# A Mamba-2 style mixer beside an 8-expert FFN on eight cores: projection and gate work interleaved with the scan, the causal mask moved from TensorE to VectorE

## The chip, the cores and the metric

The kernel runs on the 8 cores of one Trainium2 chip, each with its own copy of the program and no exchange between them. A time is the device time of the slowest core in microseconds (us). TensorE (PE) has two clock levels, 1.2 and 2.4 GHz; a granted clock of 0.50 in the profile is the lower one, 1.00 the upper.

## What is computed

```python
xn = layernorm(x)                                  # x: (4, 2048, 2048)
# mixer: 64 heads of 64, state 128, chunks of 256 tokens
gate, hbc, dt = split(xn @ in_proj_w + in_proj_b)  # 4096 | 4352 | 64 columns
hs, Bm, Cm = split(silu(causal_conv4(hbc)))
dt = softplus(dt + dt_bias);  A_cum = cumsum(-exp(A_log) * dt)     # in the chunk
M  = (Cm @ Bm.T) * exp(A_cum[l] - A_cum[s]) * dt[s]  for s <= l, else 0   # per head
y  = M @ hs + exp(A_cum) * (Cm @ state) + D * hs
state = exp(A_cum[-1]) * state + (Bm * decay).T @ (hs * dt)
mixer = rmsnorm(y * silu(gate)) * norm_weight @ out_proj_w + out_proj_b
# FFN: top 2 of 8 experts by softmax weight, all experts computed for all tokens
ffn = sum_e weight_e * ((silu(xn @ w1[e]) * (xn @ w3[e])) @ w2[e])
out = x + mixer + ffn
```

## The kernel before

A core has 1024 tokens of one sequence. Since the scan's state comes from the tokens ahead of them, it also runs the first 1024 tokens of the sequence (the halo, masked out by `sb_hm` on cores that need none). The program is written for five engines by `Prog`: each helper (`mm` L279, `tr`, `tt`, `ts`, `stt`, `act`, `cp`, `dma`) appends one instruction to its engine's list together with the semaphore waits that its read and write keys ask for. Nothing is reordered afterwards: an engine runs its instructions in the order in which the Python code emits them, and an instruction that waits holds up all that stand behind it on that engine. Every line of a helper is one line in the profile (L281 all matmuls, L289 `tt`, L294 `ts`, L300 `stt`, L305 `act`, L309 copies), so the operands tell the groups apart.

The stages, in order of time:

- `emit_ln` (L348): layer norm and transposition of 2 x 8 blocks of 128 tokens, then the router.
- `scanprep` (L476), once per pair of chunks (512 tokens): 34 tiles of 128 columns and one tile for `dt`. A tile is 16 matmuls of 512 columns into bank 0 or 1, a ScalarE copy with bias into `proj_c`, on VectorE two copies of 3 columns, a multiplication and three `stt` (the convolution), then two ScalarE Silu into the arena (`hs_slot`). Weights come by GpSimd's DMA queue into `wab`, two buffers of two tiles.
- `scancore` (L541), once per chunk: an introduction (cumulative sum, Exp, transpositions, the matrix `gt_sb`), then eight groups `g` (L590) of eight heads. A group transposes `hs` (8 matmuls), copies it to `hsTM`, scales it into `hsW` by 16 small VectorE operations, casts the state to `s16g`, runs its heads, and then updates the state `S` by 16 matmuls, one more, and two VectorE operations. The heads (L615) run only with `out=True`, that is not in the halo.
- `epilogue` (L685), once per chunk of the core's own tokens: 32 tiles `ft` of 16 matmuls of 256 columns, ScalarE Silu, VectorE multiplication into `y`, ScalarE Square, and a matmul that sums the squares into bank 4; then Sqrt, reciprocal and 32 `stt` that put the normed result into the arena.
- output projection (4 chunks), FFN (8 experts), and the final addition.

In the part that the change touches the order is: `scanprep` halo pair 0, `scancore` halo chunks 0 and 1 (h0, h1 below), the same for pair 1 (h2, h3), then `scanprep` m0, `scancore` m0, `epilogue` 0, `scancore` m1, `epilogue` 1, `scanprep` of the second pair, `scancore` m2, `epilogue` 2, `scancore` m3, `epilogue` 3.

One head before is: two f32 matmuls that spread row `h` of `acum` over 128 partitions, each followed by a matmul of `diagn_b` with `lstr_b` that adds -1e30 above the diagonal (bank 2 or 3); a matmul for `ea16` (bank 4 or 5); two Exp, two `stt` into `mth`; Identity of `ea16` and its product `cmsc`; three matmuls into `ybank`; for every second head one `stt` into `y_tile`. `mth`, `ea_s`, `cmsc` and the banks are double, by the parity of the head:

```python
mm(psf(bb)[..], id64fs[:, h:h+1].to_broadcast(..), acum, ..)   # twice, with
mm(psf(bb)[..], diagn_b, lstr_b[..], ..)                       # the mask each
act(erh[sb_i], psf(bb)[..], AF.Exp, bias=negacumT[..])
stt(mth[..], erh[sb_i], dtT[..], gt_sb[..], ALU.mult, ALU.mult)
```

Of the kernel before, what the change touches and what calls it, by code (L numbers as in the profile page):

```python
# [12 lines left out]
F32 = mybir.dt.float32  # L13
# [5 lines left out]
D = 2048  # L19
# [138 lines left out]
def build_nc():  # L158
# [31 lines left out]
    diagneg = din("diagneg", (128, 128))  # L190
    lstrict = din("lstrict", (128, 2 * LC))
# [25 lines left out]
    diagn_b = sbt("diagn_b", (128, 128), BF16)  # L217
    lstr_b = sbt("lstr_b", (128, 2 * LC), BF16)
# [12 lines left out]
    badt_comb = sbt("badt_comb", (64, 1), F32)  # L231
# [104 lines left out]
    tt(badt_comb.ap(), sb_badt.ap(), sb_dtb.ap(), ALU.add,  # L336
       reads=("sb_badt", "sb_dtb"), writes=("badtc",))
# [10 lines left out]
    def emit_ln(x_hbm, xout, xkey):  # L348
        for i in range(8):
            buf = ln_a if i % 2 == 0 else ln_b  # L350
            lq = ln_q[:, (i % 2) * 1024:(i % 2) * 1024 + D] if False else ln_q
            bk = f"lnbuf{i % 2}"
            so = (i % 2) * 4
            dma("sync", buf, x_hbm[i * 128:(i + 1) * 128, :], writes=(bk,))
            pr.op("vector", lambda e, b=buf, so=so: e.reduce_sum(  # L355
                stat.ap()[:, so:so + 1], b, axis=AX.X, negate=True),
                reads=(bk,), writes=(f"st0{so}",))
            ts(stat.ap()[:, so:so + 1], stat.ap()[:, so:so + 1], 1.0 / D, None,
               ALU.mult, reads=(), writes=(f"st0{so}",))
# [83 lines left out]
    s16g_ = SC.bf16(512)
    hsTM_ = SC.bf16(1024)
    hsW_ = SC.bf16(1024)
    _prh_off = SC.top
    prh = [SC.f32(LC) for _ in range(2)]
    erh = [SC.f32(LC) for _ in range(2)]
    mth = [SC.bf16(LC) for _ in range(4)]
    ea_s = [SC.bf16(LC) for _ in range(2)]  # L450
    cmsc = [SC.bf16(LC) for _ in range(2)]
    sgroll = [mth[2], mth[3]]
    sqroll = [sc_t.ap().bitcast(BF16)[:, 2 * (_prh_off + i * LC):][:, 0:LC]
              for i in range(2)]
    rst_row_ap = SC.f32(LC, parts=1)
    rst16_ap = SC.bf16(LC, parts=1)

    class _A:
        def __init__(self, ap_):
            self._ap = ap_  # L460
        def ap(self):
            return self._ap
    acum, ea16, wsc, dtc, abt = _A(acum_), _A(ea16_), _A(wsc_), _A(dtc_), _A(abt_)
    negacumT, dtT, wscT, bmTM = _A(negacumT_), _A(dtT_), _A(wscT_), _A(bmTM_)
    exal, rowd, gt_sb, s16g = _A(exal_[:, 0:1]), _A(rowd_), _A(gt_), _A(s16g_)
    rst_row, rst16 = _A(rst_row_ap), _A(rst16_ap)
    hsTM_t, hsW_t = _A(hsTM_), _A(hsW_)
    bmcm_t, dtb_t = _A(bmcm_ap), _A(dtb_ap)

    def y_tile(ft):  # L470
        return yreg[:, ft * 256:(ft + 1) * 256]

    def sg_tile(i):
        return sgroll[i % 2]

    def scanprep(region, pair, xsrc, XK):  # L476
# [491 lines left out]
```

How the kernel before makes its waits and increments, by code:

```python
                def runner(e, eng=eng):  # L118
                    for item in self.items[eng]:
                        if item[0] == "op":
                            _, fn, incname, n = item
                            inst = fn(e)
                            if incname is not None:
                                inst.then_inc(self.sems[incname], n)
                        else:
                            _, s, v = item
                            e.wait_ge(self.sems[s], v)
```

## Time and profile before

| what | us |
|---|---|
| median of the 2 runs shown | 11097.01 (10894.69 to 11299.33) |
| the profiled execution | 10433.91 |
| its span, core 2 (the slowest) | 10432.4 |
| spans of the eight cores | 10291.9 to 10432.4 |
| stretch of the trace from the first `scanprep` to the last `epilogue` | 236 to 3748 |

All numbers of the trace are of core 2 in the profiled execution. A row of a group of instructions gives line, engine, operation, out<-in with shapes, count, then busy us and mean ns of one, then the engine's idle time ahead of them and what ended it. A row of a timeline gives start, duration, engine, line, operation, and in brackets the idle time before it and what ended it; rows of one kind that follow each other are merged.

### The profile page before, as it was taken

Reading aid. Unit: us, or ns where it says so; the run is one execution under the profiler, and the core shown is the slowest. Engines: PE = TensorE matmul, PEld = TensorE weight load, DVE = VectorE, ACT = ScalarE, POOL = GpSimd, SP = SyncE. Lnnn points to the kernel's source line nnn. Section 1 sums busy time; section 2 is a strip of 40 time slices with the busy share of each in tenths; the row PEclk is TensorE's granted clock in tenths of the full one; section 3 lists DMA queues with packets and bytes.
Section 4 is the critical chain, followed back from the end, with each engine's and each line's share of the span. In section 5 each row is a group of like instructions: output and inputs, shape, how many; then the busy total and the mean of one; then the engine's idle time right before and its main releaser. Section 6 shows DMA issues by size and latency. Waiting matters only on the chain.

```text
span 10432.4 us, 99886 instructions; the slowest of 8 cores (10291.9 to 10432.4 us)
## 1 busy us (share of the span) xinstructions
PE 8230.7 (79%) x35284; PEld 3764.2 (36%) x35820; DVE 2735.2 (26%) x5806; ACT 975.6 (9%) x2083; POOL 622.5 (6%) x1174
## 2 busy tenths in 40 slices
PE   1553776766766655599899899999999999999996
PEld 1222333332332333344334334434443444443342
DVE  5555431315313200011221221122122112212213
ACT  1111211112111100000000000000000000000000
POOL 0000000000000001100000000000000000000000
PEclk9776655557555577899999999999999999998886
DMA  2331203034030156544343333434333343333332
GB/s 76 70 59 32 50 1 65 1 59 75 1 59 7 31 96 110 103 70 77 60 78 65 65 71 70 78 60 79 65 68 70 73 81 57 73 65 65 65 65 81
DMA packets 175118, 650.02 MB, mean 62 GB/s; under 512 B 21040, under 2 KB 21424, under 8 KB 170544
## 3 DMA queue, kind: packets, MB, share of 16 engines
q0 software_dynamic: 168416, 609.55, 32.7%
q1 hardware_dynamic: 6224, 34.05, 1.0%
q8 instruction: 306, 5.01, 0.2%
q14 instruction: 172, 1.41, 0.1%
HBM read 1244.61 MB, written 8.39 MB: 120 GB/s over the span
## 4 chain that ended last, share of the span: by engine, by line
PE 70%; DMA 10%; DVE 9%; issue 6%; ACT 3%; DVEq 0%; POOL 0%; ACTq 0%; SPq 0%; POOLq 0%; another core or an unknown queue 0%
PE psb L281 70%; DMA sc_t<-wo_t 4%; DMA sc_t<-w_n 3%; DVE sc_t L294 3%; ACT sc_t L305 3%; DMA sc_t<-wa_t 2%; DVE sc_t L300 2%; DVE sc_t L289 1%; DVE sc_t L309 1%; DMA sc_t<-x_main 1%; DVEq L127 0%; DVE arena_t L300 0%; DVE stat L355 0%; POOL sc_t L270 0%; PE psb L285 0%
## 5 line engine op out<-in xcount | busy, mean ns | idle before, releaser
L281 PE MATMUL psb<-xn_t,sc_t 128*128 128x512 bf16 (+2 forms) x19202 | 4318.9, 386 | 189.2 <-DMA sc_t<-wa_t 44.8
L281 PE MATMUL psb<-sc_t 128*128 128x512 bf16 (+2 forms) x10926 | 2491.3, 384 | 1059.2 <-DVE sc_t L300 390.8
L281 PEld LDWEIGHTS psb<-xn_t,sc_t 128*128 128x128 bf16 (+1 forms) x19552 | 1981.0, 103 | 2501.0 <-issue 592.0
L281 PEld LDWEIGHTS psb<-sc_t 128*128 128x128 bf16 (+1 forms) x11112 | 1085.5, 105 | 2466.5 <-issue 1531.6
L289 DVE TENSOR_TENSOR sc_t<-psb,sc_t 128x512 bf16<-128x512 f32 x512 | 354.2, 692 | 3158.5 <-PE psb L281 3130.5
L289 DVE TENSOR_TENSOR arena_t<-arena_t,psb 128x512 f32<-128x512 f32 x1024 | 703.9, 687 | 1512.3 <-PE psb L281 1459.0
L305 ACT ACTIVATE sc_t<-psb 128x512 bf16<-128x512 f32 (+1 forms) x768 | 404.2, 526 | 5458.0 <-PE psb L281 5305.7
L281 PE MATMUL psb<-sc_t,id64fs 64*128 64x256 f32 x1024 | 622.5, 710 | 32.7 <-DVE sc_t L309 32.6
L281 PE MATMUL psb<-arena_t,sc_t 128*128 128x256 bf16 x2048 | 346.7, 341 | 281.6 <-DMA sc_t<-wo_t 260.9
L270 POOL DMA_DIRECT2D sc_t<-w_t x512 | 271.0, 532 | 3836.4 <-PE psb L281 2434.8
L289 DVE TENSOR_TENSOR sc_t<-sc_t 128x256 bf16<-128x256 bf16 (+3 forms) x652 | 310.9, 477 | 689.4 <-ACT sc_t L305 662.6
L300 DVE SCALAR_TENSOR_TENSOR sc_t<-sc_t 128x256 bf16<-128x256 f32 x512 | 226.1, 482 | 866.8 <-ACT sc_t L305 866.4
L281 PEld LDWEIGHTS psb<-arena_t,sc_t 128*128 128x128 bf16 x2048 | 236.2, 120 | 392.1 <-issue 325.7
L305 ACT ACTIVATE sc_t<-psb,sc_t 128x256 f32<-128x256 f32 x512 | 215.8, 472 | 1306.0 <-PE psb L281 1099.1
L300 DVE SCALAR_TENSOR_TENSOR sc_t<-sc_t,convw 128x512 f32<-128x512 f32 x408 | 306.5, 751 | 42.9 <-DVE sc_t L300 0.5
L281 PEld LDWEIGHTS psb<-sc_t,id64fs 64*128 64x128 f32 x1024 | 255.5, 309 | 149.7 <-issue 149.7
L294 DVE TENSOR_SCALAR sc_t<-sc_t 128x64 bf16<-128x64 bf16 (+1 forms) x1028 | 250.5, 244 | 124.1 <-ACT sc_t L305 9.9
L281 PE MATMUL psb<-sc_t,onescb 128*1 128x256 bf16 x128 | 42.0, 328 | 258.0 <-ACT sc_t L305 258.0
L270 POOL DMA_DIRECT2D sc_t<-w_n x256 | 135.6, 559 | 1642.6 <-PE psb L281 1641.8
L270 POOL DMA_DIRECT2D sc_t<-wb_t x128 | 67.8, 530 | 2305.7 <-PE psb L281 1957.7
L281 PE MATMUL psb<-lstr_b,diagn_b 128*128 128x256 bf16 x512 | 201.9, 394 | 0.0
L294 DVE TENSOR_SCALAR arena_t<-psb,sb_bo 128x256 f32<-128x256 f32 x64 | 25.4, 474 | 596.7 <-PE psb L281 596.7
(83 smaller groups left out, 1677.4 us busy)
## 6 DMA issues: line engine op xcount, KB each, us to landing
sc_t<-w_t POOLq DMA_DIRECT2D x512, 512.0 KB, 6.3
sc_t<-w_n POOLq DMA_DIRECT2D x256, 512.0 KB, 15.0
sc_t<-wa_t POOLq DMA_DIRECT2D x136, 512.0 KB, 5.3
sc_t<-wb_t POOLq DMA_DIRECT2D x128, 512.0 KB, 5.1
sc_t<-wo_t POOLq DMA_DIRECT2D x128, 512.0 KB, 6.0
sc_t<-x_main SPq DMA_DIRECT2D x16, 1024.0 KB, 6.9
sc_t<-x_halo SPq DMA_DIRECT2D x8, 1024.0 KB, 6.0
o_out<-sc_t SPq DMA_DIRECT2D x8, 1024.0 KB, 4.8
```

The source lines that it names most:

```text
L270: pr.items[q].append(("op", lambda e, d=dst, s=src: e.dma_start(out=d, in_=s), semname, 16))
L281: e.matmul(o, l, r, start=a, stop=b),
L289: return pr.op(eng, lambda e, o=out, x=a, y=b, k=opk: e.tensor_tensor(o, x, y, op=k), reads=reads, writes=writes)
L294: return pr.op(eng, lambda e, o=out, x=a, s=s1: e.tensor_scalar(o, x, s, None, op0=op0), reads=reads, writes=writes)
L300: return pr.op("vector", lambda e, o=out, x=a, s=s1, y=b: e.scalar_tensor_tensor(o, x, s, y, op0=op0, op1=op1), reads=reads, writes=writes)
L305: e.activation(o, i, f, bias=b, scale=s, accum_out=a),
L309: return pr.op(eng, lambda e, o=out, i=in_: e.tensor_copy(o, i), reads=reads, writes=writes)
```

## The change

- `scanprep` and `epilogue` become generators (`prep_gen`, `epi_gen`) that emit one tile at a time. `scancore` gets a list of such generators and calls `pump` at fixed points: 2 tiles after the first transpositions, 2 after `gt_sb`, and in each group one after `s16g`, one after each head, and one at the group's end (three there in the halo, which has no heads).
- Halo: `scanprep` pair 1 is pumped in h0 and h1, `scanprep` m0 in h2 and h3. Own tokens: the second `scanprep` is pumped in m0, `epilogue` 0 in m1, `epilogue` 1 in m2, `epilogue` 2 in m3; `epilogue` 3 follows alone. An unfinished list carries over or is drained.
- Banks 6 and 7 now belong to the pumped tiles. The head's banks are 3 and 4 (`acum` in the first half, `ea16` in the second), `y` has bank 5 alone, `hs` is transposed into bank 2 alone and copied by one operation of 1024 columns. `mth`, `ea_s`, `cmsc` are single.
- The mask is no longer two matmuls but two VectorE additions of `mks_t` into `prh` ahead of each Exp. `acum` is spread once per head, not twice.
- The bias of a projection tile is added by VectorE, not ScalarE; `dt`'s two biases are two operations. `y` becomes bf16 in two halves by the parity of the chunk. The sums of squares go to the tile's own bank and are added up by VectorE in `stats_row`. `emit_ln` uses one set of statistics, not two.

```diff
+    def prep_gen(region, pair, xsrc, XK, par):
...
-            bi = cti % 2
+            bi = 6 + cti % 2
...
-                act(proj_c[bi][:, 3:515], psf(bi, 512), AF.Identity,
-                    bias=sb_ba.ap()[:, cti:cti + 1],
-                    reads=(f"ps{bi}", "sb_ba"), writes=(pk,))
+                ts(pjc[:, 3:515], psf(bi, 512), sb_ba.ap()[:, cti:cti + 1], None,
+                   ALU.add, reads=(f"ps{bi}", "sb_ba"), writes=(pk,))
...
+            yield
+    def epi_gen(c, par):
...
+            act(sgroll[ft % 2], psf(gb, 256), AF.Silu, bias=sb_bg.ap()[:, ft:ft + 1],
+                reads=(f"ps{gb}", "sb_bg"), writes=exw)
+            tt(y_tile(c, ft), y_tile(c, ft), sgroll[ft % 2], ALU.mult,
+               reads=(yk(c, ft), f"sg{ft % 2}"), writes=(yk(c, ft),))
...
+            act(sqroll[ft % 2], y_tile(c, ft), AF.Square,
+                reads=(yk(c, ft),), writes=sqw)
+            mm(psb[gb].ap()[0:1, 256:512], onescb.ap(), sqroll[ft % 2], True, True,
+               reads=(f"sq{ft % 2}", "onescb"), writes=(f"ps{gb}",))
...
+                tt(stats_row, stats_row, psb[gb].ap()[0:1, 256:512], ALU.add,
+                   reads=(f"ps{gb}",), writes=("strow",))
+            yield
...
+    def pump(fillers, n=1):
+        for _ in range(n):
+            while fillers:
+                try:
+                    next(fillers[0])
+                    break
+                except StopIteration:
+                    fillers.pop(0)
+            else:
+                return
...
             cp(s16g, S[:, g * 512:(g + 1) * 512], reads=("S",), writes=("s16g",))
+            pump(fillers, 1)
...
-                    for sb_i in range(2):
-                        mm(psf(bb)[:, sb_i * 256:(sb_i + 1) * 256],
-                           id64fs.ap()[:, h:h + 1].to_broadcast([64, 128]),
-                           acum.ap(), sb_i == 0, False, reads=("id64fs", "acum"),
-                           writes=(f"ps{bb}",), inc=False)
-                        mm(psf(bb)[:, sb_i * 256:(sb_i + 1) * 256],
-                           diagn_b.ap(),
-                           lstr_b.ap()[:, sb_i * 256:(sb_i + 1) * 256],
-                           False, sb_i == 1, reads=("diagn", "lstr"),
-                           writes=(f"ps{bb}",), inc=(sb_i == 1))
+                    bb = 3 + (h % 2)
+                    mm(psf(bb)[:, 0:256], id64fs.ap()[:, h:h + 1].to_broadcast([64, 128]),
+                       acum, True, False, reads=("id64fs", "acum"),
+                       writes=(f"ps{bb}",), inc=False)
+                    mm(psf(bb)[:, 256:512], id64b.ap()[:, h:h + 1].to_broadcast([64, 128]),
+                       ea16, False, True, reads=("id64b", "ea16"),
+                       writes=(f"ps{bb}",))
                     for sb_i in range(2):
+                        tt(prh[sb_i], psf(bb)[:, 0:256],
+                           mks_t.ap()[:, sb_i * 256:(sb_i + 1) * 256], ALU.add,
+                           reads=(f"ps{bb}", "mks"), writes=(f"prh{sb_i}",))
+                        act(erh[sb_i], prh[sb_i], AF.Exp,
+                            bias=negacumT[:, sb_i * 64 + h:][:, 0:1],
+                            reads=(f"prh{sb_i}", "negacumT"), writes=(f"erh{sb_i}",))
+                        stt(mth[sb_i], erh[sb_i], ...
...
+                    pump(fillers, 1)
...
+            pump(fillers, 1 if out else 3)
...
+        fl = [prep_gen("m", 1, xn, XN, 1)]
+            scancore(0, 0, True, 0, fl)
+                fl.append(epi_gen(0, 0))
+            scancore(1, 1, True, 0, fl)
```

How the instructions move is seen at three places. In the rows `sc_t` is the scratch memory (weights, `acum`, `mth` and the rest), `xn_t` the normed tokens, `arena_t` the arena, `psb` PSUM. The first is TensorE between two heads of chunk m0. Before, a head is two pairs of `id64fs` and `diagn_b`, one `id64b`, and three matmuls into `y`:

```order
L281 MATMUL psb<-sc_t 64x256 x3
L281 MATMUL psb<-sc_t,id64fs 128x256
L281 MATMUL psb<-lstr_b,diagn_b 128x256
L281 MATMUL psb<-sc_t,id64fs 128x256
L281 MATMUL psb<-lstr_b,diagn_b 128x256
L281 MATMUL psb<-sc_t,id64b 128x256
L281 MATMUL psb<-sc_t 64x256 x3
```

Of the changed kernel, the same place; the 16 matmuls from `xn_t` are one tile of the second `scanprep`:

```order
L276 MATMUL psb<-sc_t 64x256 x3
L276 MATMUL psb<-xn_t,sc_t 128x512 x16
L276 MATMUL psb<-sc_t,id64fs 128x256
L276 MATMUL psb<-sc_t,id64b 128x256
L276 MATMUL psb<-sc_t 64x256 x3
L276 MATMUL psb<-xn_t,sc_t 128x512 x16
```

The tile stands behind the three matmuls into `y` of one head and ahead of the first matmul of the next.

The second place is VectorE there. Before, two heads and the `stt` into `y_tile` (the row with `arena_t`):

```order
L300 SCALAR_TENSOR_TENSOR sc_t<-sc_t 128x256 x2
L289 TENSOR_TENSOR sc_t<-sc_t 128x256
L300 SCALAR_TENSOR_TENSOR sc_t<-sc_t 128x256 x2
L289 TENSOR_TENSOR sc_t<-sc_t 128x256
L300 SCALAR_TENSOR_TENSOR sc_t<-arena_t,sb_dexp,psb 128x256
```

Of the changed kernel, from the last product (`cmsc`) of one head to the `stt` into `y_tile`; the rows with `sb_ba`, `prev_t` (`prev3_t`) and `convw` are the tile, those with `mks_t` the mask:

```order
L284 TENSOR_TENSOR sc_t<-sc_t 128x256
L289 TENSOR_SCALAR sc_t<-psb,sb_ba 128x512
L304 COPY sc_t<-prev_t 128x3
L304 COPY prev_t<-sc_t 128x3
L289 TENSOR_SCALAR sc_t<-sc_t,convw 128x512
L295 SCALAR_TENSOR_TENSOR sc_t<-sc_t,convw 128x512 x3
L284 TENSOR_TENSOR sc_t<-psb,mks_t 128x256
L295 SCALAR_TENSOR_TENSOR sc_t<-sc_t 128x256
L284 TENSOR_TENSOR sc_t<-psb,mks_t 128x256
L295 SCALAR_TENSOR_TENSOR sc_t<-sc_t 128x256
L284 TENSOR_TENSOR sc_t<-sc_t 128x256
L295 SCALAR_TENSOR_TENSOR sc_t<-arena_t,sb_dexp,psb 128x256
```

The tile's whole convolution stands between the products of one head and the mask of the next; within a head, the second mask now stands behind the first `stt`.

The third place is ScalarE in chunk m1, where tiles of `epilogue` 0 are pumped. Before, the heads (two Exp, one Identity) end, and then the tiles of the epilogue begin (the row with `sb_bg` is Silu, the row under it Square):

```order
L305 ACTIVATE sc_t<-psb,sc_t 128x256 x2
L305 ACTIVATE sc_t<-psb 128x256
L305 ACTIVATE sc_t<-psb,sb_bg 128x256
L305 ACTIVATE sc_t<-sc_t 128x256
L305 ACTIVATE sc_t<-psb,sb_bg 128x256
L305 ACTIVATE sc_t<-sc_t 128x256
```

Of the changed kernel (x3 is one Square and the two Exp of the next head, the row under it the Identity):

```order
L300 ACTIVATE sc_t<-psb,sb_bg 128x256
L300 ACTIVATE sc_t<-sc_t 128x256 x3
L300 ACTIVATE sc_t<-psb 128x256
L300 ACTIVATE sc_t<-psb,sb_bg 128x256
L300 ACTIVATE sc_t<-sc_t 128x256 x3
L300 ACTIVATE sc_t<-psb 128x256
```

Silu and Exp now take turns at every head that has a tile behind it.

## Rows read from the trace of the kernel before

**Rows 1.** Windows of four stages: us, busy us of PE, PEld, DVE, ACT, POOL, clock, DMA, GB/s.

```profile
443.00:618.00 175.00, 47.11 (x430) 31.56 (x432) 106.93 (x354) 1.82 (x6) 0.53 (x1) 0.50 0.03 6
...
1173.00:1577.00 404.00, 292.82 (x851) 123.59 (x851) 138.30 (x402) 72.34 (x195) 0.54 (x1) 0.50 0.02 3
1577.00:1769.00 192.00, 111.31 (x545) 68.92 (x545) 27.48 (x65) 31.59 (x67) 16.88 (x32) 0.62 0.51 88
2369.00:2554.00 185.00, 127.22 (x502) 53.21 (x512) 102.23 (x205) 49.57 (x107) 18.30 (x33) 0.86 0.53 94
```

**Rows 2.** Timeline of one head in chunk m0.

```profile
1303.69 1.22 PE L281 MATMUL psb<-sc_t,id64fs 64*128 64x256 f32 x2
...
1304.84 0.40 PE L281 MATMUL psb<-lstr_b,diagn_b 128*128 128x256 bf16 x1
...
1306.32 0.39 PE L281 MATMUL psb<-lstr_b,diagn_b 128*128 128x256 bf16 x1
...
1306.64 0.39 PE L281 MATMUL psb<-sc_t,id64b 64*128 64x256 bf16 x1
1306.92 0.84 ACT L305 ACTIVATE sc_t<-psb,sc_t 128x256 f32<-128x256 f32 x2 [4.33 <-PE psb L281]
1307.57 0.88 DVE L300 SCALAR_TENSOR_TENSOR sc_t<-sc_t 128x256 bf16<-128x256 f32 x2 [3.22 <-ACT sc_t L305]
...
1308.20 1.00 PE L281 MATMUL psb<-sc_t 128*64 128x256 bf16 x3 [1.16 <-DVE sc_t L300]
1308.37 0.29 DVE L289 TENSOR_TENSOR sc_t<-sc_t 128x256 bf16<-128x256 bf16 x1
...
1309.14 1.21 PE L281 MATMUL psb<-sc_t,id64fs 64*128 64x256 f32 x2
```

**Rows 3.** Timeline from the last head of one group to the first of the next.

```profile
1225.35 1.86 PE L281 MATMUL psb<-sc_t 128*64 128x256 bf16 x19 [1.27 <-DVE sc_t L300]
...
1229.25 0.95 DVE L309 COPY sc_t<-psb 128x512 bf16<-128x512 bf16 x2
...
1236.04 0.87 DVE L300 SCALAR_TENSOR_TENSOR sc_t<-sc_t 128x256 bf16<-128x256 f32 x2
1236.67 1.00 PE L281 MATMUL psb<-sc_t 128*64 128x256 bf16 x3 [3.54 <-DVE sc_t L300]
```

**Rows 4.** Groups of instructions, whole span, shapes apart: the nearest to the new ones.

```profile
L289 DVE TENSOR_TENSOR sc_t<-sc_t,psb 128x512 f32<-128x512 f32 x128 | 88.0, 687 | 91.4 <-PE psb L281 84.4 <-DVE sc_t L289 0.5
...
L289 DVE TENSOR_TENSOR sc_t<-sc_t 128x256 f32<-128x256 f32 x128 | 54.4, 425 | 641.3 <-ACT sc_t L305 641.3
...
L305 ACT ACT_TABLE_LOAD x22 | 28.2, 1283 | 774.0 <-DMA sc_t<-w_t 671.2 <-PE psb L281 40.3 <-DVE sc_t L548 33.2
```

**Rows 5.** Timeline of projection tiles in a `scanprep`.

```profile
691.24 0.17 DVE L309 COPY sc_t<-prev_t 128x3 f32<-128x3 f32 x1 [1.49 <-ACT sc_t L305]
...
694.73 0.72 ACT L305 ACTIVATE arena_t<-sc_t 128x256 bf16<-128x256 f32 x2 [3.59 <-DVE sc_t L300]
...
699.62 0.72 ACT L305 ACTIVATE arena_t<-sc_t 128x256 bf16<-128x256 f32 x2 [3.59 <-DVE sc_t L300]
...
701.74 12.50 PE L281 MATMUL psb<-sc_t 128*128 128x512 bf16 x48 [5.91 <-DMA sc_t<-wa_t]
```

**Rows 6.** Timeline of epilogue tiles: the first of `epilogue` 0, and a later one.

```profile
1577.10 3.57 PE L281 MATMUL psb<-xn_t,sc_t 128*128 128x256 bf16 x16 [2.11 <-DVE sc_t L289]
1580.75 1.28 ACT L305 ACT_TABLE_LOAD   x1 [8.42 <-PE psb L281]
...
1583.71 0.37 PE L281 MATMUL psb<-sc_t,onescb 128*1 128x256 bf16 x1 [3.03 <-ACT sc_t L305]
...
1644.29 3.43 PE L281 MATMUL psb<-xn_t,sc_t 128*128 128x256 bf16 x16
...
1649.69 0.27 PE L281 MATMUL psb<-sc_t,onescb 128*1 128x256 bf16 x1 [1.97 <-ACT sc_t L305]
```

**Rows 7.** Timeline of ScalarE where chunk m1 begins.

```profile
1770.92 1.28 ACT L305 ACT_TABLE_LOAD   x1 [16.61 <-DVE sc_t L548]
1772.21 0.91 ACT L305 ACTIVATE sc_t<-sc_t 64x256 bf16<-64x256 f32 x3
```

More of the change, by code:

```diff
@@ L443, in build_nc @@
[L443 to L446, printed above, removed]
+    sgroll = [cacc_b[0].bitcast(BF16)[:, i * 256:(i + 1) * 256] for i in range(2)]
+    sqroll = [cacc_b[0].bitcast(BF16)[:, 512 + i * 256:512 + (i + 1) * 256]
+              for i in range(2)]
+    stats_row = cacc_b[1][0:1, 0:256]
+    rst_row = cacc_b[1][0:1, 256:512]
+    rst16 = cacc_b[1].bitcast(BF16)[0:1, 0:256]
+    S = SC.f32(INTER)
+    bmcm = [SC.bf16(1024) for _ in range(2)]
+    dtb = [SC.f32(512, parts=64) for _ in range(2)]
@@ L447, in build_nc @@
+    acum = SC.f32(LC, parts=64)
+    ea16 = SC.bf16(LC, parts=64)
+    wsc = SC.f32(LC, parts=64)
+    abt = SC.f32(LC, parts=64)
+    negacumT = SC.f32(128)
+    dtT = SC.f32(128)
+    wscT = SC.f32(128)
+    bmTM = SC.bf16(256)
+    exal = SC.bf16(2, parts=64)[:, 0:1]
+    rowd = SC.bf16(64, parts=1)
+    gt_sb = SC.f32(2 * LC)
+    s16g = SC.bf16(512)
+    hsTM = SC.bf16(1024)
+    hsW = SC.bf16(1024)
     prh = [SC.f32(LC) for _ in range(2)]
     erh = [SC.f32(LC) for _ in range(2)]
-    mth = [SC.bf16(LC) for _ in range(4)]
@@ L450, in build_nc @@
[L450 to L476, printed above, removed]
+    mth = [SC.bf16(LC) for _ in range(2)]
@@ new lines, in pump, with drain, scancore @@
+    def pump(fillers, n=1):
[6 more added lines that the diff above has]
+                    fillers.pop(0)
+            else:
+                return
+    def drain(fillers):
+        while fillers:
+            try:
+                next(fillers[0])
+            except StopIteration:
+                fillers.pop(0)
+    def scancore(c, cc, out, par, fillers):
+        dkb = f"dtb{par}"
+        bkb = f"bmcm{par}"
+        dtsl = dtb[par][:, cc * 256:(cc + 1) * 256]
+        ts(abt, dtsl, aneg.ap(), None, ALU.mult,
+           reads=(dkb, "aneg"), writes=("abt",))
@@ L548, in scancore @@
         pr.op("vector", lambda e: e.tensor_tensor_scan(
-            acum.ap(), onesr.ap(), abt.ap(), 0.0, op0=ALU.mult, op1=ALU.add),
+            acum, onesr.ap(), abt, 0.0, op0=ALU.mult, op1=ALU.add),
             reads=("onesr", "abt"), writes=("acum",))
-        act(ea16.ap(), acum.ap(), AF.Exp, reads=("acum",), writes=("ea16",))
-        act(exal.ap(), acum.ap()[:, 255:256], AF.Exp, reads=("acum",), writes=("exal",))
-        act(wsc.ap(), acum.ap(), AF.Exp, bias=acum.ap()[:, 255:256], scale=-1.0,
+        act(ea16, acum, AF.Exp, reads=("acum",), writes=("ea16",))
@@ L554, in scancore @@
+        act(exal, acum[:, 255:256], AF.Exp, reads=("acum",), writes=("exal",))
+        act(wsc, acum, AF.Exp, bias=acum[:, 255:256], scale=-1.0,
             reads=("acum",), writes=("wsc",))
[L555 to L557 removed]
+        tt(wsc, wsc, dtsl, ALU.mult, reads=(dkb,), writes=("wsc",))
         for sb_i in range(2):
[L559 removed]
+            for si, srcx in enumerate((acum, dtsl, wsc)):
```

373 lines of the change are left out of this document (165 added, 208 removed).

## Prediction

> **What bounds the kernel now.** I read the windows by stage first. The changed part ends at about 3748 us of a 10,432 us span; what follows it (output projection, FFN) is untouched. A chunk's scan takes 404 us, an epilogue 192, a `scanprep` 185, two halo chunks 175 [rows 1]. No engine is full in the scan: PE is busy 293 of 404 us, VectorE 138, ScalarE 72. The clock is 0.50 in both scans and 0.86 in `scanprep`. So waits must be read, and the timeline of one head shows them [rows 2]. The order on PE is spread, mask, spread, mask, `ea16` (1303.69 to 1306.92), then two Exp (first `stt` 0.65 us after the first Exp), two `stt` (first matmul into `y` 0.63 us later), three matmuls, and at 1309.14 the next head. That is 5.45 us in a ring: the next spread stands behind matmuls that wait for the `stt`. Engines idle in turn. 64 x 5.45 = 349 us; the other 55 us are the introduction and eight group starts. From the last head of a group to the first of the next it is 11.32 us between the first matmuls into `y`, 5.9 more than within a group, because VectorE scales `hsW` [rows 3].
>
> **The sum rests on order.** The change puts other work into these idle times, but each engine keeps its written order. A pumped tile's matmuls stand between one head's matmuls into `y` and the next head's spread, and its VectorE work stands ahead of the next mask. So they lie in the ring, not beside it. Only spread and `ea16` of the next head run under a tile's convolution.
>
> **The head without a tile.** The two mask matmuls and one spread leave PE. Step by step, at the 1.2 GHz level: spread 1.15 (1303.69 to 1304.84); `ea16` until its reader starts 0.60 (as 1306.32 to 1306.92); mask addition 0.42 and hop 0.16; Exp to `stt` 0.65; `stt` 0.44; second mask addition, with its hop, 0.58; Exp to `stt` 0.65; `stt` 0.44; product 0.29 and hop 0.16; last matmul into `y` 0.33 [rows 2]. Together 5.87 us, 0.42 more than now: the second addition stands behind the first `stt`, which waits for the first Exp, so what was pipelined over two engines becomes a chain. The addition itself (PSUM and SBUF in, 128x256 f32) isn't in the trace. Bounds: 0.425 with both inputs in SBUF, 0.687 for 512 columns with one in PSUM [rows 4]; I take the first, half the columns at nearly the full fixed cost. That is 256 x 0.42 = 108 us. At a group's start the first two Exp no longer finish under `hsW`: VectorE is free at about 1236.0 minus 0.2 (one copy of 1024 columns for two of 512 in 0.95 us [rows 3]; I take 0.75), then come 3.8 us of the chain. 11.32 becomes about 13.8, 2.1 more than the head's own loss: 32 x 2.1 = 67. **Scan: +175 us.**
>
> **ScalarE's tables.** Silu and Exp each ask for a load of 1.28 us when the other ran before (22 loads in the span [rows 4]). At the start of `epilogue` 0 the load begins only after the wait for PE, 8.42 us idle, and the sum of squares then waits 3.03 us instead of the 1.97 of later tiles [rows 6]; where m1 begins, ScalarE is idle 16.61 us and loads only after `acum` is there [rows 7]. So a load isn't done in the wait, it follows it. After the change each head with a tile has two, one ahead of Silu, one ahead of Exp: 2.56 us in the ring. A rule of the Trainium skill speaks against the change here: ScalarE: Activation LUTs, sections "What ACT_TABLE_LOAD costs" and "Table sets: the hidden batching unit", asks for calls batched by table set, and prices a switch at 1283 ns for the load plus some 1380 ns of drain. The load agrees with the trace's 1283 ns; no drain shows in rows 7, where the activation begins 1.29 us after the load. By the page's price each switch would cost 1.38 us more, two on 93 heads 257 in all, and the sum below would be +666; no term, range or chance here uses that.
>
> **The second `scanprep` in m0.** 35 tiles: 4 in the introduction, 4 after `s16g`, 24 behind heads, 3 at group ends (g=0 to 3); 40 heads have none. Behind a head: last matmul 0.33; 16 matmuls of 512 columns, 6.85 us at the lower clock (16 of 256 took 3.43 [rows 6]) or 3.43 at the upper; hop 0.2; VectorE 4.15; first Exp 3.4 later (load, two Silu 0.72, load, hops; without loads 0.85); from there to the last matmul 3.21. For the 16 I take 6.0: a run of 48 took 12.50 [rows 5], as if 11 went at the lower level before the clock rose. The 4.15: 691.24 to 694.63 is the chain without the bias [rows 5], the bias in VectorE another 0.7 (the 0.687 of rows 4). Together 17.3, against 5.87: 24 x 11.4 = 274. The 4 after `s16g` cost 4.15 + 2.8 = 7 each, 28 (their matmuls lie under `hsW`); the 3 at group ends 8.8 each, 26; the introduction, two pairs of 14.4, 29. In all 357 for 185: **+172 us.** A projection tile alone has a period of 4.89 us (694.73 to 699.62 [rows 5]); the pipelining with the next tile is what gets lost.
>
> **Three epilogues in m1 to m3.** 23 tiles behind heads, 4 in the introduction, 3 after `s16g`, 2 at group ends, and the tail. Behind a head: 0.33 + 16 matmuls 3.3 + wait 1.97 and load 1.28, less 0.14 for the bf16 product (0.29 for 0.425), + sum of squares 0.3 + spread 1.15 + 0.60 + addition, hop and load 1.86 + 3.21 = 13.9, 8.0 more than a head without. The spread can't run ahead, since the sum of squares stands before it and waits for Square. 23 x 8.0 = 184; introduction 23; after `s16g` 3 x 4.4 = 13; group ends 2 x 6 = 12; the tail (Sqrt, reciprocal, 32 `stt`) 11. 243 for 192: **3 x 51 = +153 us.** The added `stats_row` operation lies under spread and `ea16`; without that cover it would cost 0.42 x 96 = 40.
>
> **Halo.** No heads, so tiles fill idle PE and run three in a row. VectorE per group: 8.1 for the scan (`hsW` 5.5, updates 1.5, cast, copy) plus 4 x 4.2, with a stall of 1: 26 us. h0 with its 35 tiles: 8 x 26 + 26 = 234, for 87.5 + 185. Twice: -77. h1 and h3 -2 each, the first `scanprep` -5 (its bias no longer waits behind Silu; the weights' DMA, 5.91 us of wait in rows 5, then ends last), `epilogue` 3 -5: **-91 us.** If all tiles ran at the lower clock, PE would set 33 us a group and the gain would turn into a loss of 15.
>
> Layer norm with one set of statistics costs nothing: its chain runs through `ln_q` anyway. GpSimd's queue issues the same loads later or earlier, with at least 12 us per tile instead of 5.3, so no wait for weights is added.
>
> **Sum:** 175 + 172 + 153 - 91 = +409 us, +3.9% on the profiled execution's 10,434: 10,843. Its span and its time are 1.5 us apart. The two runs shown lie 461 and 865 us above it with the same program; that spread isn't explained by the rows, so I add the sum to their median: 11,097 + 409 = 11,506. A measurement tells about 2% (209 us) from no change.
>
> **Rivals.**
> - *Loads off the path.* If ScalarE loaded tables while it waits, 93 heads with tiles would save 2.56 each, 238: +171, 1.6%, no change. For it: ScalarE is idle four fifths of the scan. Against: rows 6 and 7, where the load follows the wait both times. Chance 0.10.
> - *The clock rises.* With the tiles' runs PE could be granted 2.4 GHz in the scan. Spread, `ea16` and last matmul fall by half: the head 4.94 (0.51 less than now, -130), groups +67, a projection tile with its head 13.8 (+102 for the stage), epilogues 11.1 (-6 for three), halo -91: -58 us, not slower. It decides at the head: below 5.45 the scan itself gains. For it: 0.86 in `scanprep`. Against: the scan now has PE busy at 73% and is granted 0.50; after, its heads are less dense. Chance 0.05.
> - *The tiles are free.* If they ran wholly inside the ring's waits: +175 - 185 - 3 x 192 - 91 = -677, 6.5% faster. For it: VectorE idle 266 of 404 us. Against: the written order. It decides where a head with a tile takes under 10.9 us. Chance 0.07.
>
> **How the numbers follow.** The forecast has 0.78, and with it slower by over 2%; within 2% has 0.15 (the first two rivals); faster by over 2% 0.07 (the third). The forecast's own range is +230 (the load for Exp hidden, 93 x 1.28 = 119; runs of 16 at the upper clock, 62) to +560 (halo without gain 106, runs at the lower clock 19, addition at 0.48 for 31). On the times: low 10,434 + 230 = 10,664, the profiled execution plus the least sum; high 11,299 + 409 = 11,708, the slower of the two runs plus the sum, which also holds 11,097 + 560. What is left out is mainly the two cases that are not slower.
>
> **What would show it.** Right: in m0 a head without tile takes about 5.9 us, one with a projection tile 16 to 18, and one with an epilogue tile 13 to 15; table loads number over 180 instead of 22; PE's idle time ahead of the spread matmul falls to Silu's and Square's wait; m0 takes some 800 us, m1 to m3 some 690 each, the halo chunk with tiles about 234. The clock stays near 0.50 in heads without tiles. Wrong: few loads on the path, a head with a tile under 11 us, or a granted clock above 0.8 in the scan.

## The result and the profile after

The changed kernel is slower: 1.0266 times the time before, 95% interval 1.0236 to 1.0297. It takes 10,609 to 10,616 us, the kernel before 10,321 to 10,355; runs of either kernel in which cores of a die were granted a lower clock take longer and are left out, here and in the times below. (Over all runs the medians are 11,258.77 us after and 10,612.83 before.)

From here on *the stretch* is the time from the first scan of the halo (`tensor_tensor_scan` in h0) to the first load of the output projection. It holds all that the change touches but the first `scanprep`, and the cores agree on it: over the eight it is 3298 to 3329 us before, median 3306, and 3584 to 3593 after, median 3590. So the changed part costs +284 us, about the whole difference of the times. Rows of after are of core 5 (its span is 10,596.7 us, before 10,336.1).

The windows of after answer to [rows 1]: h0 with 35 projection tiles, m0 with the second projections, m1 with a gate, and the last gate alone.

```profile
442.00:672.00 230.00, 160.12 (x769) 70.13 (x769) 180.96 (x411) 30.15 (x76) 18.47 (x35) 0.86 0.45 79
1069.00:1827.00 758.00, 333.91 (x1155) 138.90 (x1155) 317.92 (x763) 174.17 (x316) 18.48 (x35) 0.64 0.14 24
1827.00:2502.00 675.00, 290.22 (x1140) 152.11 (x1140) 228.47 (x620) 176.43 (x310) 16.88 (x32) 0.55 0.15 25
3835.00:4017.00 182.00, 109.44 (x572) 68.15 (x570) 28.32 (x78) 34.12 (x73) 14.77 (x28) 0.68 0.48 81
```

In h0 the mixture pays: 230 us where a halo scan and the projections behind it took 279.6 (from h1's scan to h2's, core 5). In m1 it doesn't: 675 us for a scan of 404 and a gate of 192, and PE is busy 43% of it, VectorE 34%, ScalarE 26%: no engine is near full.

A head without a tile, to be held against [rows 2]:

```profile
1645.53 1.22 PE L276 MATMUL psb<-sc_t,id64fs 64*128 64x256 f32 x2
...
1646.55 0.41 PE L276 MATMUL psb<-sc_t,id64b 64*128 64x256 bf16 x1
1647.14 0.43 DVE L284 TENSOR_TENSOR sc_t<-psb,mks_t 128x256 f32<-128x256 f32 x1 [2.09 <-PE psb L276]
1647.71 0.51 ACT L300 ACTIVATE sc_t<-sc_t 128x256 f32<-128x256 f32 x1 [3.25 <-DVE sc_t L284]
1648.39 0.48 DVE L295 SCALAR_TENSOR_TENSOR sc_t<-sc_t 128x256 bf16<-128x256 f32 x1 [0.83 <-ACT sc_t L300]
1648.79 0.42 DVE L284 TENSOR_TENSOR sc_t<-psb,mks_t 128x256 f32<-128x256 f32 x1
...
1649.36 0.51 ACT L300 ACTIVATE sc_t<-sc_t 128x256 f32<-128x256 f32 x1 [1.14 <-DVE sc_t L284]
...
1650.04 0.49 DVE L295 SCALAR_TENSOR_TENSOR sc_t<-sc_t 128x256 bf16<-128x256 f32 x1 [0.83 <-ACT sc_t L300]
...
1650.67 0.61 PE L276 MATMUL psb<-sc_t 128*64 128x256 bf16 x2 [1.15 <-DVE sc_t L295]
1651.21 0.50 PEld L276 LDWEIGHTS psb<-sc_t,id64fs 64*128 64x128 f32 x2 [0.22 <-issue]
```

Read the start times downwards: from the first addition on, each operation begins at about the end of the one above it. The second addition (1648.79) reads the same bank as the first and could have run at 1647.57; it stands behind the first `stt` on VectorE's queue, which waits for the first Exp. 5.68 us from spread to spread, 5.45 before.

A head of m0 with a projection tile, from its 16 matmuls to those of the next:

```profile
1203.09 5.94 PE L276 MATMUL psb<-xn_t,sc_t 128*128 128x512 bf16 x16
...
1208.96 0.69 PE L276 MATMUL psb<-sc_t,id64fs 64*128 64x256 f32 x2
1209.14 0.75 DVE L289 TENSOR_SCALAR sc_t<-psb,sb_ba 128x512 f32<-128x512 f32 x1 [5.39 <-PE psb L276]
...
1213.47 1.28 ACT L300 ACT_TABLE_LOAD   x1 [11.38 <-DVE sc_t L295]
1214.76 0.72 ACT L300 ACTIVATE arena_t<-sc_t 128x256 bf16<-128x256 f32 x2
1215.50 1.28 ACT L300 ACT_TABLE_LOAD   x1
1216.80 0.51 ACT L300 ACTIVATE sc_t<-sc_t 128x256 f32<-128x256 f32 x1
...
1219.62 0.61 PE L276 MATMUL psb<-sc_t 128*64 128x256 bf16 x2 [1.08 <-DVE sc_t L295]
1220.16 0.13 PEld L276 LDWEIGHTS psb<-xn_t,sc_t 128*128 128x128 bf16 x2 [0.24 <-issue]
```

PE works for six us, then VectorE for four, then ScalarE for four with its two loads, then the head's chain: 17.07 us. ScalarE sat idle 11.38 us and still loads its table only at 1213.47, when the convolution is done, as in [rows 6, 7]. A head with a gate tile shows the same in 13.6 us:

```profile
1911.48 3.31 PE L276 MATMUL psb<-xn_t,sc_t 128*128 128x256 bf16 x16
...
1914.87 1.28 ACT L300 ACT_TABLE_LOAD   x1 [4.46 <-PE psb L276]
...
1917.80 0.37 PE L276 MATMUL psb<-sc_t,onescb 128*1 128x256 bf16 x1 [3.01 <-ACT sc_t L300]
...
1920.27 1.28 ACT L300 ACT_TABLE_LOAD   x1 [2.72 <-DVE sc_t L284]
...
1925.07 1.25 PE L276 MATMUL psb<-xn_t,sc_t 128*128 128x256 bf16 x5
```

Groups of instructions, core 5, shapes apart: the loads were 22 in [rows 4], and the mask addition is the operation that [rows 4] could only bound:

```profile
L300 ACT ACT_TABLE_LOAD x212 | 272.0, 1283 | 1597.0 <-PE psb L276 1013.8 <-DVE sc_t L295 328.2 <-DVE sc_t L284 247.0
L284 DVE TENSOR_TENSOR sc_t<-psb,mks_t 128x256 f32<-128x256 f32 x512 | 216.1, 422 | 277.2 <-PE psb L276 277.2
```

### The profile page after: what moved, and what is told of

The parts are those of the page before. It is cut to its first block, busy times and chain, and to the rows that moved or that the text cites. A ratio compares the mean times of both kernels' runs of the same rounds, so it can differ in the third digit from the quotient of the medians.

```text
span 11226.2 us, 98498 instructions; the slowest of 8 cores (10552.1 to 11226.2 us)
## 1 busy us (share of the span) xinstructions
PE 8288.0 (74%) x34250; PEld 3709.5 (33%) x34796; DVE 3081.6 (27%) x6517; ACT 1178.8 (11%) x2133; POOL 617.2 (5%) x1172
## 4 chain that ended last, share of the span: by engine, by line
PE 66%; DVE 12%; DMA 8%; issue 7%; ACT 6%; DVEq 1%; POOL 0%; ACTq 0%; SPq 0%; POOLq 0%; another core or an unknown queue 0%
PE psb L276 65%; ACT sc_t L300 4%; DVE sc_t L289 4%; DMA sc_t<-wo_t 4%; DMA sc_t<-w_n 3%; DVE sc_t L284 3%; DVE sc_t L295 3%; ACT L300 2%; DMA sc_t<-wa_t 1%; DVE sc_t L304 1%; DVEq L127 1%; DMA sc_t<-x_main 1%; DVE arena_t L295 0%; PE psb L280 0%; DVE stat L345 0%
## 5 line engine op out<-in xcount | busy, mean ns | idle before, releaser
L276 PE MATMUL psb<-xn_t,sc_t 128*128 128x512 bf16 (+1 forms) x19195 | 4756.4, 414 | 136.1 <-DMA sc_t<-w_t 16.4
L276 PE MATMUL psb<-sc_t 128*128 128x512 bf16 (+2 forms) x10923 | 2634.5, 398 | 1825.7 <-DVE sc_t L295 1278.8
L276 PEld LDWEIGHTS psb<-xn_t,sc_t 128*128 128x128 bf16 x19552 | 2088.3, 108 | 2765.1 <-issue 1789.9
L276 PEld LDWEIGHTS psb<-sc_t 128*128 128x128 bf16 (+1 forms) x11112 | 1111.2, 107 | 3439.7 <-issue 2859.7
L300 ACT ACTIVATE sc_t<-sc_t 128x256 f32<-128x256 f32 (+5 forms) x708 | 366.1, 519 | 1424.9 <-DVE sc_t L284 1029.5
L284 DVE TENSOR_TENSOR sc_t<-sc_t 128x256 bf16<-128x256 bf16 (+2 forms) x652 | 293.9, 451 | 575.6 <-ACT sc_t L300 548.8
L276 PE MATMUL psb<-sc_t,id64fs 64*128 64x256 f32 x512 | 292.7, 670 | 0.0
L284 DVE TENSOR_TENSOR sc_t<-psb,mks_t 128x256 f32<-128x256 f32 x512 | 215.8, 421 | 276.4 <-PE psb L276 276.4
L284 DVE TENSOR_TENSOR sc_t<-sc_t,psb 128x512 f32<-128x512 f32 (+2 forms) x380 | 175.3, 461 | 299.8 <-PE psb L276 220.8
```

What stands on the lines that cost most here:

```text
L276: e.matmul(o, l, r, start=a, stop=b),
L284: return pr.op(eng, lambda e, o=out, x=a, y=b, k=opk: e.tensor_tensor(o, x, y, op=k), reads=reads, writes=writes)
L300: e.activation(o, i, f, bias=b, scale=s, accum_out=a),
```

## The experiments

Theory: head and tile form one ring of in-order queues, PE to VectorE to ScalarE and back, in which every piece adds up; the mask chain and the table loads are two pieces of it. Rivals: the loads lie beside other work; the mask alone makes the loss; or the engines' work itself is the bound. The stretch of every kernel, median of the eight cores:

| kernel | edit of the changed kernel | expected us | measured us | less changed kernel |
|---|---|---|---|---|
| before | | | 3306 | -284 |
| changed | | | 3590 | 0 |
| e1 | no Silu, so no loads | 3345 | 3291 | -299 |
| e2 | both mask additions first | 3280 | 3251 | -339 |
| e3 | own-token tiles alone | 3345 | 3311 | -279 |
| e4 | mask on TensorE | 3462 | 3455 | -135 |
| e5 | tiles in two parts | 3090 | 2899 | -691 |
| e6 | e2 and tanh for Silu | 3055 | 3261 | -329 |
| e7 | e2, e5, e6, early spread | 2600 | 2438 | -1152 |
| e8 | e7, own-token tiles alone | 2820 | 2696 | -894 |
| e9 | e7, Silu in the halo | 2330 | 2330 | -1260 |
| e10 | e7 with Silu everywhere | 2650 | 2354 | -1236 |
| e11 | e2 and e5 | 2600 to 2700 | 2571 | -1019 |

The expected numbers are those of the theory; where a text below gives a difference, it is put on 3590. Where a text names the stretch or the gain of an earlier run (3315, 3592, 3324, -280), it is that of a single core, not the median. Times and stretches agree: e2 takes 10,292 us, some 320 less than the changed kernel, e9 9348, some 1260 less.

**e1, e2: are loads and mask chain in the path?**

```diff
-act(dst, cac[..], AF.Silu, ..)          # prep_gen and epi_gen
+act(dst, cac[..], AF.Identity, ..)
```

> The changed kernel with every Silu replaced by Identity: Silu is left out of the computation, everything else is as it was. The table loads then fall from 212 to some 20. Theory (a load starts only when its engine's turn comes, so it stands in the ring PE, ACT, DVE of a head with a tile): 190 x 1.28 = some -245 us against the changed kernel, so some +30 us against before (ratio 1.00). Rival (the loads lie beside the 16 matmuls of the tile and cost nothing): no change against the changed kernel, ratio 1.027.

```diff
 for sb_i in range(2):
     tt(prh[sb_i], psf(bb)[:, 0:256], mks_t.ap()[..], ALU.add, ..)
+for sb_i in range(2):
     act(erh[sb_i], prh[sb_i], AF.Exp, ..)
```

> The changed kernel with one edit: in a head both mask additions come first, then both Exp, then both products; nothing is left out. Theory (the two chains addition, Exp, product stand one behind the other on VectorE's queue because the second addition is queued behind the first product): a head without a tile falls from 5.68 to about 4.5 us, 256 heads x 1.2 = some -310 us against the changed kernel, ratio about 0.997. Rival (the head is bound by TensorE, or by the sum of VectorE's work): under 50 us.

Both rivals fall. In e1 the loads drop from 212 to 12 and the stretch by 299 us, 1.50 for each of 200: the load's 1.28 us and a little more. A head with a projection tile falls from 17.0 to 13.7 us, one with a gate tile from 13.6 to 10.3. In e2 one line of Python gives 339 us, more than the whole loss. One head of e2 (core 5):

```profile
1638.38 1.22 PE L276 MATMUL psb<-sc_t,id64fs 64*128 64x256 f32 x2
...
1639.98 0.76 DVE L284 TENSOR_TENSOR sc_t<-psb,mks_t 128x256 f32<-128x256 f32 x2 [0.95 <-PE psb L276]
1640.56 0.91 ACT L300 ACTIVATE sc_t<-sc_t 128x256 f32<-128x256 f32 x2 [3.26 <-DVE sc_t L284]
1641.24 0.89 DVE L295 SCALAR_TENSOR_TENSOR sc_t<-sc_t 128x256 bf16<-128x256 f32 x2 [0.50 <-ACT sc_t L300]
...
1641.98 0.90 PE L276 MATMUL psb<-sc_t 128*64 128x256 bf16 x3 [2.17 <-DVE sc_t L295]
...
1642.81 0.50 PEld L276 LDWEIGHTS psb<-sc_t,id64fs 64*128 64x128 f32 x2 [0.23 <-issue]
```

The second addition now runs under the first Exp: 4.43 us instead of 5.68. So the mask on VectorE was worth a gain of a microsecond a head over the 5.45 before; the order in which it was written made it a loss.

**e3, e4: which half of the change costs what?**

```diff
-fl = [prep_gen("m", 1, ..)]; scancore(0, .., fl); fl.append(epi_gen(0, 0)); ...
+for c in range(4):
+    if c == 2: run prep_gen("m", 1, ..) to its end
+    scancore(c, c % 2, True, c // 2, []); run epi_gen(c, c // 2) to its end
```

> The changed kernel with the tiles of the own tokens run alone, as before the change (projections ahead of chunk 2, gate and norm after each chunk); the tiles inside the halo's chunks stay, nothing is left out. Theory (a tile put behind a head is not hidden, it costs more than alone): the scan keeps the price of the mask, 32 groups x 4.0 = +128 us, the halo keeps its -103, so some +30 us against before, ratio 1.003, 245 us less than the changed kernel. Rival (the tiles are hidden to a good part and the mask addition makes the loss): the tiles come back on top, 185 + 3 x 192 = 760 us, ratio up to 1.10.

```diff
-tt(prh[sb_i], psf(bb)[..], mks_t.ap()[..], ALU.add, ..); act(erh[sb_i], prh[sb_i], AF.Exp, ..)
+mm(.. acum ..); mm(.. diagn_b, lstr_b ..)     # twice; ea16 into bank 0 or 1
+act(erh[sb_i], psf(bb)[.., sb_i * 256:..], AF.Exp, ..)
```

> The changed kernel with the mask added by TensorE into the exponent's bank, as before the change, and Exp reading that bank; the tiles stay between the heads, nothing is left out. Theory (the two additions of 0.42 us are in the head's chain, less the matmuls that they replaced): an unfilled group of 8 heads back to 49.6 us from 53.6, 32 x 4.0 = -128 us against the changed kernel, ratio 1.014. Rival 1 (the additions are hidden beside the tiles): no change, 1.027. Rival 2 (TensorE is the bound at its lower clock): slower than the changed kernel.

Both come out near their numbers, and their rivals fall. The tiles put between the heads cost 279 us (e3), the mask 135 (e4); the halo gives about 104 back (h0 to m0, core 5: 730.7 before, 627.3 after). 279 + 135 - 104 = 310, against 284 measured: the parts add up to within 26 us.

**e5: is it the order, not the work?** The tile's matmuls are moved ahead of the head's three matmuls into `y`, its other part stays behind the head.

```diff
+yield                                     # in prep_gen and epi_gen, behind the 16 matmuls
-mm(psb[gb].ap()[0:1, 256:512], onescb.ap(), sqroll[ft % 2], ..)
+ssq(ft - 1)                               # this matmul, with the next tile's 16
+pump(fillers, 1)                          # in the head, ahead of the matmuls into y
```

> The changed kernel with each tile issued in two parts: its 16 matmuls stand in a head ahead of the three output matmuls, the VectorE and ScalarE part behind the head, the sum-of-squares matmul of the gate's tile with the next tile's matmuls. Silu, its table loads and the order of the mask additions stay, nothing is left out. Measured from the first scan of the halo to the first load of the output projection (before 3315 us, changed kernel 3592). Theory (head and tile stand in one ring of in-order queues, so they add up whatever engine is free): a head with a gate tile falls from 13.6 to about 9.3 us and one with a projection tile from 17.1 to about 13.5, 100 x 4.3 + 33 x 3.5 = some -500 us, so about 3090. Rival (the engines' work or the table loads alone make the time, not the order): under 100 us of gain, 3490 or more.

-691 us with the same instructions, the same loads and the same mask order; only places in the queues changed. This is the experiment that separates ring from work: the rival allowed 100. m0 fell from 758 to 616 us and m1 from 675 to 497 (core 5), more than worked out: a head with a gate tile takes 6.4 to 6.8 us where 9.3 was expected. The clock is a rival that I hadn't named, since some runs of 16 matmuls of a gate tile now take 1.9 us instead of 3.3. The windows of m0 and m1 in e5 (core 5) say what it can be worth:

```profile
1076.00:1692.00 616.00, 328.36 (x1155) 138.70 (x1155) 315.96 (x764) 174.19 (x316) 18.72 (x35) 0.65 0.17 30
1692.00:2189.00 497.00, 263.15 (x1140) 140.91 (x1140) 224.12 (x620) 176.46 (x310) 16.88 (x32) 0.59 0.20 34
```

The granted clock is 0.65 and 0.59, after 0.64 and 0.55 in the changed kernel. PE is busy 33 us less in the two chunks together, which are 320 us shorter, so the clock can have given about a tenth of it.

**e6: the loads without leaving Silu out.**

```diff
-act(dst, cac[..], AF.Silu, ..)
+act(pjc[:, 3:515], cac, AF.Tanh, ..)                  # cac holds half the convolution
+stt(dst, pjc[..], 1.0, cac[..], ALU.add, ALU.mult, ..)
```

> The changed kernel with the order of e2 and with Silu computed as (tanh(v) + 1) v of half the argument, since Tanh and Exp follow each other without a table load in the router's rows; one more VectorE product per tile, nothing is left out. Theory (loads and mask chain are separate terms of the ring and add up): e1 gave -280 and e2 -341 against the changed kernel, less 0.5 us for the product in each of 170 tiles: 3592 - 280 - 341 + 85 = some 3055 us from the first scan to the output projection. Rival (the two gains are the same wait seen twice): about 3250, as e2 alone.

A miss: 3261, where the rival said 3250. The loads do go (19 left). The Trainium skill (ScalarE: Activation LUTs, "Table sets: the hidden batching unit") puts exp and tanh in one set, and the trace agrees. But the price of the product was mis-sized: I took 0.5 us and left the halo's 70 tiles out of the count. h0 to h1 takes 280 us instead of 227, so a projection tile pays 53 / 35 = 1.5 us, and the halo some 106. With that price in m0 (35 x 1.5 = 53), the gains of e1 (-69) and e2 (-86) there add up to -102, and -105 was measured. A gate tile, run alone at the end, pays 31 / 32 = 1.0 us; with that price m1 to m3 and the last gate pay some 124. That makes 283 of the 309 us by which the sum of the two gains was missed; 26 aren't placed. The rival doesn't hold either: in m1 a head with a gate tile takes 10.2 us, against 12.0 in e2, so without the loads it is still shorter. The rival's number came out by another cause.

**e7, e8: the ring opened.**

```diff
 cmsc = ...                                # head h
+pump(fillers, 1)                          # tile: 16 matmuls
+spread(h + 1)                             # was at the start of head h + 1
 three matmuls into y
```

> The order of e2, the two parts of e5 and the tanh of e6 together, and the next head's spread issued ahead of the output matmuls of this one; nothing is left out. Theory (with the ring opened, a head with a tile lasts as long as its busiest engine): a gate tile's head some 6 us, a projection tile's some 9, a head alone some 3.7; chunk 0 of the own tokens about 510 us, chunks 1 to 3 about 420 each, the last gate 183, so about 2600 us from the first scan to the output projection, 700 less than before the change (ratio about 0.93). Rival (VectorE's queue stays the bound, since the tile's part is queued ahead of the next head's additions): no better than 2900.

> The kernel e7 with the tiles of the own tokens run alone, as in e3; nothing is left out. Theory (tiles that really lie beside the heads are worth what they take alone, less what they add to VectorE): 3324 of e3, less 256 heads x (5.68 - 3.7) = 507, so about 2820, 200 us above e7. Rival (mixing is worth nothing even when the ring is open): no more than e7.

e7 is 162 us better than worked out: in m1 a head alone takes 3.4 us and one with a gate tile 4.3, where 3.7 and 6 were expected. Its rival (2900) and that of e8 (no more than e7) fall. e8 keeps all edits but runs the own-token tiles alone: 258 us more (16 of them since the tanh projections take 205 us alone, the Silu ones of e3 189). So the idea of the change, work of a tile between the heads, is worth 258 us once the order lets it overlap, and costs 279 where it doesn't (e3).

**e9 to e11: which edit carries it?** e9 takes tanh out of the halo's projections, e10 takes it out everywhere, e11 also takes the early spread out.

> The kernel e7 with Silu itself again in the projection tiles of the halo's chunks, where no Exp of a head stands between two tiles; tanh stays in the second projections of the own tokens and in the gates. Nothing is left out. Theory (in e6 and e7 the halo took 280 us from the first chunk's scan to the second's, 227 in e2: the tanh tile is bound by VectorE and the product is added to it): 2 x 53 us come back, 2438 - 107 = some 2330 us from the first scan to the output projection, some 9370 in all, faster than both kernels. Rival (the halo's extra has another cause): 2438, as e7.

> The kernel e7 with Silu and its table loads again everywhere: order, two parts and the early spread, without tanh. Nothing is left out. Theory (the loads stay in the path of the next head's Exp, whatever the order): 2 x 1.28 us in some 165 heads with a tile come on top of e9, 2330 + 420 = 2750, less the product of tanh (about 0.45 x 130 + 1.3 x 33 = 100), so about 2650. Rival (with the ring open ScalarE has slack and hides them): 2330 - 100, about 2230.

> The kernel e10 without the early spread: order and two parts alone, Silu kept. Nothing is left out. Theory (the spread stands in the ring of every head): 256 x about 1.0 us more than e10, about 250, and 200 to 300 less than e5 (2903) from the order. Rival (the order's gain of e2 was the tiles', not the heads'): as e5, 2900.

e9 lands on its number. e10 contradicts its theory, and misses the rival's 2230 as well: with 212 loads instead of 20 the stretch is 24 us longer, 0.12 for each of 192. This is a net price, since e10 is also without the products that the tanh needs: VectorE works 107 us less in its stretch (1585 against 1693). If all of that lay in e9's path, the loads alone would cost 131 us, 0.68 each; so they cost between 0.12 and 0.68, where they cost 1.50 each in the ring. Its timeline in m1 (core 0) shows how they lie:

```profile
1597.58 1.91 PE L276 MATMUL psb<-xn_t,sc_t 128*128 128x256 bf16 x16 [1.05 <-DVE sc_t L284]
...
1598.16 1.28 ACT L300 ACT_TABLE_LOAD   x1
...
1599.45 0.91 ACT L300 ACTIVATE sc_t<-sc_t 128x256 f32<-128x256 f32 x2
...
1600.65 1.28 ACT L300 ACT_TABLE_LOAD   x1
...
1600.88 0.76 PE L276 MATMUL psb<-sc_t 128*64 128x256 bf16 x3 [0.46 <-DVE sc_t L295]
...
1601.94 0.47 ACT L300 ACTIVATE sc_t<-psb,sb_bg 128x256 bf16<-128x256 f32 x1
1602.14 1.91 PE L276 MATMUL psb<-xn_t,sc_t 128*128 128x256 bf16 x16 [0.50 <-DMA sc_t<-wb_t]
```

Both loads begin with no idle time ahead of them, one under the tile's matmuls, one under the matmuls into `y`; a head with a gate tile takes 4.56 us here, 13.6 in the changed kernel. From the first load to the end of the Silu behind the second (1602.41) ScalarE has no break, so the loads fill what was its idle time, and in this head little of that is left. VectorE no longer waits for the spread, as its group in e10 shows against the 277.2 us above:

```profile
L284 DVE TENSOR_TENSOR sc_t<-psb,mks_t 128x256 f32<-128x256 f32 x512 | 191.8, 417 | 2.2 <-PE psb L276 1.7 <-DVE sc_t L284 0.2
```

e11 against e10 gives the early spread: 217 us, 0.85 for each of 256 heads. Against e5 the order of e2 gives 328 us, a little more than the 200 to 300 expected. (The text's other number, 250 above e10 as it was expected, would be 2900 and doesn't agree with this one.) e9 is the fastest: 9348 us, 10,346 for the kernel before on the same chip, one run each, 0.904. e10, with no arithmetic changed, takes 9371 to 9379 in three runs. Windows of e9 (core 5) for h0, m0 and m1:

```profile
443.00:671.00 228.00, 160.00 (x769) 69.59 (x769) 181.35 (x410) 30.15 (x76) 18.47 (x35) 0.86 0.46 79
1069.00:1541.00 472.00, 298.78 (x1155) 130.87 (x1155) 332.43 (x831) 102.11 (x234) 18.94 (x35) 0.71 0.23 39
1541.00:1897.00 356.00, 233.50 (x1140) 131.64 (x1140) 232.62 (x652) 106.93 (x263) 16.90 (x32) 0.65 0.28 48
```

VectorE is now busy 70% of m0 (42% in the changed kernel), with nearly the same work.

## Why the prediction was right in kind and too high

**The direction and the mechanism held.** Written order makes a ring; the second addition stands behind the first `stt`; loads follow the wait; tiles pay in the halo alone. e1 to e5 show each of these. The three rivals fall: the loads are in the path (e1), the tiles are not free (e3), and heads without tiles gain nothing from the clock: it is 0.50 there, and their spread takes 1.22 us as before.

**The base failed: "so I add the sum to their median".** The sum was made against the profiled execution, 10,434. The two runs shown, 10,895 and 11,299, lie far above the 10,321 to 10,355 that the result compares, so 11,097 was the wrong base, and 11,506 is far above the 10,609 to 10,616 measured. 10,434 + 409 = 10,843 was the number that the working gave; with it, +3.9% stood against +2.7% measured.

Even 10,434 was too high a base, and with it the low end of the range, 10,434 + 230 = 10,664, which lies above the measured times although the loss, +284, lies within the sum's own +230 to +560. In that execution cores 2 and 3 were slower in the FFN, which the change doesn't touch. The same window of cores 2 and 5 of the kernel before:

```profile
9000.00:10200.00 1200.00, 1135.26 (x4599) 479.07 (x4692) 239.79 (x348) 57.33 (x96) 76.11 (x144) 0.88 0.34 64
9000.00:10200.00 1200.00, 1122.71 (x5048) 490.51 (x5047) 270.47 (x393) 57.32 (x96) 80.37 (x152) 0.96 0.36 67
```

Core 2 does fewer matmuls there at a granted clock of 0.88 instead of 0.96, and takes 6683 us behind the stretch, core 5 6580; its stretch is as long as that of the other cores (3306 us). On the 10,351 us of core 0, the slowest of the six other cores, the same sum gives 10,760 and the same range 10,581 to 10,911, which holds what was measured. The spans of the cores, 10,291.9 to 10,432.4, had shown that core 2 was no common level.

**The sum failed in size: +409 predicted, +284 measured.** By its terms (core 5):

| term | predicted | measured |
|---|---|---|
| mask in heads and groups | +175 | about +128 |
| second projections in m0 | +172 | about +137 |
| three gates in m1 to m3 | +153 | about +138 |
| halo, last gate, first `scanprep` | -91 | about -112 |

- *Head without a tile*, 5.87: measured 5.68. The addition is 0.42 as taken; spread to `ea16` is 1.02 instead of 1.15, each `stt` 0.40 to the next step instead of 0.44. I had added up pieces rounded upwards, and a loss of 0.42 was a small difference of such sums: 0.23. A group of eight without tiles costs 53.6 us against 49.6; 32 x 4.0 = 128. The group's start, 2.1 predicted, is 4.0 - 8 x 0.23 = 2.2.
- *Second projections.* The head with a tile is right: 17.3 predicted, 17.07 measured. m0 takes 758 us, not 805: less the scan of 404 and 32 for the mask, 322 for 185. Behind heads it is 24 x 11.4 = 273, 274 predicted, so the other 11 tiles cost 49, not 83. The four of the introduction cost 25 of that (29 predicted), the seven after `s16g` and at group ends 24 (54 predicted). There three tiles stand one behind the other, and the matmuls of the next begin at 1244.06 us, under the convolution of the one ahead (1243.45 to 1247.7): I had priced them as if alone.
- *Gates.* 13.6 us per head, 13.9 predicted; 673 to 675 us a chunk, 690 predicted: less 404 and 32, 238 against 243, so +46 each for +51.
- *Halo.* h0 to m0 falls by 103, not 81; the group took 25.5 us against 26, h0 with tiles 230 against 234. The projections that went into it had taken some 192 us (279.6 from h1's scan to h2's, less 87.5), not the 185 that I set against them. The last gate falls from 192 to about 183. The first `scanprep` gave nothing, -5 predicted: h0's scan begins at 441.6 us in both kernels.
- *No drain.* The Trainium skill's rule for the loads (ScalarE: Activation LUTs, "What ACT_TABLE_LOAD costs") adds some 1380 ns of drain; by it the sum would have been +666. In the rows above Silu begins 1.29 us after its load, and the next load 0.02 us after the two Silu end. e1's 1.50 us per load leaves no room for it either. The Trainium skill's advice to batch by set is right for the ring (299 us in e1), and worth much less once the ring is open (24 to 131 us in e10).

About 15 us of the terms' sum (291 against 276 on core 5) aren't placed.

## What to carry to other kernels

Before work is put into an engine's idle time, look at what ends that idle time: if it is a chain through in-order queues, anything written into the chain lengthens it. Put the new work's matmuls ahead of the instruction that waits, not behind it, issue the next step's independent work early, and emit operations of one kind together, so that the second doesn't queue behind a consumer of the first. Price a table load, or any stall, by the ring it stands in: some 200 loads cost 299 us in one order and between 24 and 131 in another.

## What the runs showed of the hardware

- In heads without tiles the granted clock stayed at 0.50, as I expected (1600 to 1800 us on core 5). Over the whole of m0 it was 0.50 before, 0.64 after, 0.71 in e9. The spread right behind 16 matmuls of 512 columns took 0.69 us (1208.96), the one in a head without a tile 1.22 (1645.53).
- A table load takes 1.28 us in every run, but it costs 1.50 us where it stands in the chain (e1) and 0.12 to 0.68 where ScalarE reaches it while PE and VectorE work (e10). In none of these runs does one start before the instruction ahead of it on ScalarE has ended.
- Tanh and Exp need no load between them (19 loads in e6), Silu and Exp do (212 in the changed kernel).
